# A two-layer graph network with mixtures of experts on one core: value parts read in place, division one stage later, the second mixture summed by expert

## The chip, the cores and the metric

The kernel runs on one core of one Trainium2 chip. The metric is the device time of one execution in microseconds (us). Beside the times of plain runs there is one profiled execution, and all rows of the trace are from it.

## What is computed

The reference, cut to what matters here (x is 2048 x 512, adj 2048 x 2048 of zeros and ones, two layers):

```python
def gat(x, adj, W_seq, a1, a2, W_out, b_out):                    # 16 heads of 32
    seq = (x @ W_seq).reshape(N, H, DH)
    scores = leaky_relu(score1[:, :, None] + score2[:, None, :], 0.2)
    attn = softmax(scores + (1.0 - adj) * -65500.0)
    hidden = einsum('hij,jhd->ihd', attn, seq).reshape(N, D_IN)
    return elu(hidden @ W_out + b_out)
x = x + gat(layernorm(x), adj, ...)
x = x + gated_experts(layernorm(x))          # top 2 of 8, every token served
x = x + graph_product(layernorm(x), adj)     # symmetric normalised adjacency, then adj
# second mixture: top 2 of 8, each expert serves at most cap = 512 token slots
xg = xpad[buf]                               # buf[e, c]: token in slot c of expert e
h = gelu(einsum('ecd,edh->ech', xg, W1) + b1)
out = einsum('ech,ehd->ecd', h, W2) + b2
final = zeros(N + 1, C).at[buf].add(out * w[..., None])
x = x + final[:N]
```

## The kernel before, in words

The program is a row of stages (functions), each a block with one instruction stream per engine: TensorE (PE), VectorE (DVE), ScalarE (ACT), GpSimd (POOL) and SyncE (SP), which issues most DMAs. All engines meet at the end of a block. Within a block only semaphores order the engines. A loop written `Fori` is a jump in the instruction stream of that engine; a Python loop is written out.

**Attention** (`attention`, L497 to L692). The leaky score splits into two cases, score above zero or not. For each head, ACT writes a 0/1 mask of one case for 13 of 16 blocks of 128 rows (L584), DVE writes the other three (L619), and DVE makes an AND of each four blocks with the adjacency `adj8` (L626). For block groups 1 and 3 of four (`SPLIT`), DVE also makes the second mask, adjacency XOR first mask (`below`, L631; one such array per head parity, each of eight blocks). PE multiplies the masks, as fp8 weights, with the value parts: 32 values and a 1 per node, times one of two exponentials, in three bf16 parts that add up to fp32, 33 x 3 = 99 columns per exponential. Per head and half of the nodes, PE runs 16 row blocks times 8 column blocks, and for each a pair of matmuls (L687, L689): 99 and 99 columns in `SPLIT` groups, 198 and 99 in the others. PE's stream is a `Fori` of eight rounds, two heads each. `prepare` (L542) makes the parts of the next head: nine operations on POOL, from the end of the head before (`head`, L595), the first head's on DVE. `combine` (L633), on DVE after each half head, sums the parts out of PSUM (`acc_free`), forms numerator and denominator, takes the reciprocal (L643) and writes the quotient to `seq` (L644). DVE's order is: masks of the next head, groups 0 and 1, combine of half 0, groups 2 and 3, combine of half 1.

**Output projection** (`project_out`). POOL copies each 128-row tile of `seq` (L749, L751), PE turns it and multiplies it with W_out, ACT and DVE finish the rows.

**Second mixture** (`experts_mlp`). `route` has scattered each token's row, at up to two slots, to `sent1` (POOL, L1078). For each of eight experts SP streams eight weight chunks of 1 MB through four buffers (L1540), ACT and DVE split them in two fp32r parts (L1642, L1685), PE runs 192 matmuls up and 192 down (L319 to L321, L1613). `finish` on DVE (L1702) adds the second bias; SP's `store` (L1545) writes the rows to `back1`; POOL loads the bias of the next expert (L1729). SP also loads the residual rows `x3` back at the stage's start (L1555). PE, ACT, DVE and POOL have a `Fori` over the experts.

**Last stage** (`combine_out`). POOL gathers 32 times 128 rows out of `back1` (L1089), DVE adds each times its routing weight to the residual (L1102), and SP writes the output in six DMAs (L1129).

Of the kernel before, what the change touches and what calls it, by code (L numbers as in the profile page):

```python
# [7 lines left out]
BF16 = mybir.dt.bfloat16  # L8
# [8 lines left out]
P = 128  # L17
N = 2048
# [4 lines left out]
DH = D // H  # L23
E = 8
# [100 lines left out]
def constants(nc, k):  # L125

    with ExitStack() as st:
        c = Ctx(nc, st, "const")
        filled, shaped = c.sem("filled"), c.sem("shaped")
        with nc.Block() as block:  # L130
            @block.gpsimd
            def _(pool):
# [17 lines left out]
                pool.wait_ge(shaped, 5)  # L150
# [40 lines left out]
def project_heads(nc, k, x_sb, mean, rstd, w_hi, w_lo, seq, s1, s2, adjT, adj8, adjT_dram, isolated, iso_row):  # L191
# [3 lines left out]
    with ExitStack() as st:  # L195
# [16 lines left out]
        with nc.Block() as block:  # L212
# [24 lines left out]
            def _(act):  # L237
# [7 lines left out]
                def step(t, u, at, left):  # L245
                    if left > 1:
                        high_part(t + 1, (u + 1) % 2)
                    act.wait_ge(summed, START + t + 1)
                    act.copy(seq[:, t, :], out[u][:]).then_inc(copied, 1)
# [179 lines left out]
def softmax_factors(nc, k, s1, s2, ea, eb, g, ns2, big_s2, s1_rows, rowsum, colsum, dinv):  # L429
# [5 lines left out]
    with ExitStack() as st:  # L435
# [8 lines left out]
        topped, maxed, difs, turned, kept, wrote = (c.sem(x) for x in ("topped", "maxed", "difs", "turned", "kept", "wrote"))  # L444
        ch_s, exps, deg_ready, rooted = c.sem("chain"), c.sem("exps"), c.sem("deg_ready"), c.sem("rooted")
        with nc.Block() as block:
# [23 lines left out]
            @block.gpsimd  # L470
            def _(pool):
                pool.wait_ge(topped, 1)
                pool.partition_all_reduce(m[:], top[:], P, RMAX).then_inc(maxed, 1)

# [23 lines left out]
def attention(nc, k, adj8, seq, ea, eb, g, ns2, big_s2, s1_rows, tables):  # L498
# [6 lines left out]
    C1 = DH + 1  # L505
# [11 lines left out]

    def until_used(eng, h, j):
# [5 lines left out]
    with ExitStack() as st:  # L524
# [3 lines left out]
        below = [c.sb(f"below{u}", [P, 4 * len(SPLIT), N], FP8) for u in range(2)]  # L528
        vals = c.sb("vals", [P, NT, 2, C1])
        parts = c.sb("parts", [P, 2, NT, 2, 3, C1], BF16)  # L530
        sums = c.sb("sums", [P, HB, 2 * C1])
        num = c.sb("num", [P, HB, C1])
        inv = c.sb("inv", [P, HB, 1])
# [5 lines left out]
        cleared = c.sem("cleared")  # L539
        passed_p, passed_t = c.sem("passed_pool"), c.sem("passed_pe")  # L540

        LINKS = 9  # L542

        def prepare(ch, h, b):

            for w, e in ((0, ea), (1, eb)):
                f = e[:, :, bass.ds(h, 1)]
                ch.eng.tensor_tensor(vals[:, :, w, 0:DH], seq[:, :, bass.ds(h * DH, DH)],
                                     f.to_broadcast([P, NT, DH]), ALU.mult).then_inc(ch.sem, 1)
                ch.eng.tensor_copy(vals[:, :, w, DH:C1], f).then_inc(ch.sem, 1)  # L550
            ch.n += 4
            ch.hold()
            ch.link(ch.eng.tensor_copy(parts[:, b, :, :, 0, :], vals[:]))
            ch.link(ch.eng.tensor_tensor(vals[:], vals[:], parts[:, b, :, :, 0, :], ALU.subtract))
            ch.link(ch.eng.tensor_copy(parts[:, b, :, :, 1, :], vals[:]))
            ch.link(ch.eng.tensor_tensor(vals[:], vals[:], parts[:, b, :, :, 1, :], ALU.subtract))
            ch.link(ch.eng.tensor_copy(parts[:, b, :, :, 2, :], vals[:]))

        with nc.Block() as block:
            @block.sync  # L560
            def _(sp):
# [11 lines left out]
                sp.wait_ge(cleared, 16 * len(tables))  # L573
# [34 lines left out]
            def _(dve):  # L608
                ch = Chain(dve, ch_v)

                def masks(h, q):
# [15 lines left out]
                    if q in SPLIT:  # L627
                        s = SPLIT.index(q)
                        rest = below[u][:, 4 * s:4 * s + 4, :].rearrange("p t n -> p (t n)").bitcast(I32)
# [3 lines left out]
                def combine(h, half):  # L633
                    n = 2 * h + half
                    dve.wait_ge(half_done, START + n + 1)
                    dve.tensor_reduce(sums[:].rearrange("p b (w c) -> p b w c", w=2),
# [5 lines left out]
                    ch.link(dve.tensor_tensor(num[:], sums[:, :, 0:C1], num[:], ALU.subtract))  # L642
# [1178 lines left out]
```

## Time and profile before

| | us |
|---|---|
| median of 3 runs (2387.06 to 2390.26) | 2389.68 |
| profiled execution, its own time | 2393.24 |
| its span, first to last instruction | 2391.6 |
| PE busy | 1977.8 (83%) |
| DVE busy | 1353.9 (57%) |
| ACT busy | 1053.9 (44%) |
| POOL busy | 528.0 (22%) |

The busy shares are means over stages with different limits, so they say little alone. Attention lies between 189 and 711 us of the span, the output projection between 712 and 788, the second mixture's experts between 1594 and 2332, and the last stage after that. Line numbers L are those of the kernel before.

### The profile page before, as it was taken

The numbers are of one execution on the slowest core, as the hardware profiler recorded it, in microseconds if no ns is written. First come the engines' busy times: TensorE is split into PE (matmuls) and PEld (weight loads), VectorE is DVE, ScalarE is ACT, GpSimd is POOL, SyncE is SP. The second block draws the span as 40 slices with busy tenths as digits, with TensorE's granted clock in tenths as the row PEclk, the third lists the DMA queues.
The fourth block names the chain that finished last, engine by engine and source line by source line (L and its number), as shares of the span: only waits on it lengthen the run. The fifth ranks groups of instructions, "written<-read, shape, count | busy, mean of one in ns | idle before, by whom it ended". The sixth has DMA issues, their size and how long they took to land. (4 is left out here: it accounts for less than half of the span.)

```text
span 2391.6 us, 40088 instructions
## 1 busy us (share of the span) xinstructions
PE 1977.8 (83%) x16165; PEld 1731.8 (72%) x16165; DVE 1353.9 (57%) x1687; ACT 1053.9 (44%) x1050; POOL 528.0 (22%) x365
## 2 busy tenths in 40 slices
PE   4584999999988519999935989729999999999990
PEld 4574999999986219999934878418888888888870
DVE  2667899999968617777669121533334324334323
ACT  4228888888803215555412033215435435435420
POOL 3263455544411050000055500140000000000005
PEclk7696999999999859999968999869999999999995
DMA  7608311110002076777565422245324324324307
GB/s 273 246 0 321 114 38 38 38 38 38 20 22 72 2 284 218 246 251 254 190 220 194 158 75 66 95 168 195 114 83 156 115 89 149 116 95 145 113 15 228
DMA packets 143803, 316.37 MB, mean 132 GB/s; under 512 B 10367, under 2 KB 34047, under 8 KB 139568
## 3 DMA queue, kind: packets, MB, share of 16 engines
q1 hardware_dynamic: 132800, 282.36, 33.5%
q0 software_dynamic: 10880, 32.20, 4.5%
q8 instruction: 98, 1.61, 0.3%
q14 instruction: 25, 0.20, 0.0%
HBM read 243.40 MB, written 74.58 MB: 133 GB/s over the span
## 5 line engine op out<-in xcount | busy, mean ns | idle before, releaser
L687 PE MATMUL attn_acc<-attn_parts,attn_mask 128*128 128x198 bf16 (+1 forms) x4096 | 470.3, 231 | 56.2 <-DVE attn_mask L626 37.6
L687 PEld LDWEIGHTS attn_acc<-attn_parts,attn_mask 128*128 128x128 fp8e4 x4096 | 392.8, 100 | 60.1 <-issue 58.0
L584 ACT ACTIVATE attn_mask<-attn_s_row,gat_big_s 128x2048 fp8e4<-128x2048 f32 x208 | 395.1, 1987 | 72.1 <-PE attn_acc L689 58.4
L689 PE MATMUL attn_acc<-attn_parts,gat_adj 128*128 128x99 bf16 x2048 | 286.8, 213 | 0.0
L1685 DVE TENSOR_TENSOR moe_w_lo<-moe_raw,moe_w_hi 128x2048 fp32r<-128x2048 f32 x64 | 146.7, 2293 | 232.8 <-ACT moe_w_hi L1642 232.8
L1642 ACT CAST moe_w_hi<-moe_raw 128x2048 fp32r<-128x2048 f32 x64 | 122.1, 1908 | 221.1 <-PE moe_y_ps L1613 192.0
L689 PEld LDWEIGHTS attn_acc<-attn_parts,gat_adj 128*128 128x128 fp8e4 x2048 | 205.2, 100 | 0.0
L319 PE MATMUL moe_h_ps<-moe_x_hi,moe_w_hi 128*128 128x512 f32 x512 | 199.3, 389 | 1.6 <-DVE moe_x_lo L1690 1.6
L1613 PE MATMUL moe_y_ps<-moe_w_hi,moe_h_hi 128*128 128x512 f32 x512 | 200.0, 391 | 0.0
L1613 PE MATMUL moe_y_ps<-moe_w_hi,moe_h_lo 128*128 128x512 f32 x512 | 199.3, 389 | 0.0
L1613 PE MATMUL moe_y_ps<-moe_w_lo,moe_h_hi 128*128 128x512 f32 x512 | 199.2, 389 | 0.0
L321 PE MATMUL moe_h_ps<-moe_x_hi,moe_w_lo 128*128 128x512 f32 x512 | 199.2, 389 | 0.0
L320 PE MATMUL moe_h_ps<-moe_x_lo,moe_w_hi 128*128 128x512 f32 x512 | 199.2, 389 | 0.0
L689 PE MATMUL attn_acc<-attn_parts,attn_below 128*128 128x99 bf16 x2048 | 194.7, 209 | 0.0
L689 PEld LDWEIGHTS attn_acc<-attn_parts,attn_below 128*128 128x128 fp8e4 x2048 | 187.2, 96 | 0.0
L626 DVE TENSOR_TENSOR attn_mask<-attn_mask,gat_adj 128x2048 int32<-128x2048 int32 x64 | 170.1, 2658 | 17.6 <-ACT attn_mask L584 15.6
L1695 DVE TENSOR_TENSOR moe_h_lo<-moe_hf,moe_h_hi 128x512 fp32r<-128x512 f32 x128 | 87.7, 689 | 149.9 <-ACT moe_h_hi L1657 149.9
L1488 PE MATMUL sym_acc<-diffuse_z_hi,sym_s 128*128 128x512 f32 x256 | 105.0, 410 | 62.1 <-DVE diffuse_z_lo L1428 61.2
L1729 POOL DMA_DIRECT2D moe_b_row<-in_L_ffn_b_dram x8 | 4.4, 550 | 656.6 <-DVE moe_y L1702 650.3
L1654 ACT ACTIVATE moe_hf<-moe_h_ps,moe_b_col 128x512 f32<-128x512 f32 x128 | 88.0, 688 | 116.6 <-PE moe_h_ps L321 116.3
L1078 POOL DMA_INDIRECT sent<-one_seq,all_put_at x64 | 64.6, 1009 | 255.7 <-DVE all_put_at L1041 171.2
L319 PEld LDWEIGHTS moe_h_ps<-moe_x_hi,moe_w_hi 128*128 128x128 f32 x512 | 96.1, 188 | 21.7 <-issue 1.8
(284 smaller groups left out, 4546.7 us busy)
## 6 DMA issues: line engine op xcount, KB each, us to landing
moe_raw<-in_L_ffn_W_dram SPq DMA_DIRECT2D x64, 1024.0 KB, 5.2
moe_wg<-in_L_ffn_w_gate_dram SPq DMA_DIRECT2D x23, 768.0 KB, 6.3
moe_wu<-in_L_ffn_w_up_dram SPq DMA_DIRECT2D x23, 768.0 KB, 7.9
moe_wd<-in_L_ffn_w_down_dram SPq DMA_DIRECT2D x23, 768.0 KB, 9.4
adj_a<-in_adj_dram SPq DMA_DIRECT2D x16, 1024.0 KB, 4.8
attn_s_row<-s_rows SPq DMA_DIRECT2D x16, 1024.0 KB, 4.7
sym_a<-in_adj_dram SPq DMA_DIRECT2D x32, 512.0 KB, 4.3
sent<-all_zeros SPq DMA_DIRECT2D x1, 11776.0 KB, 38.2
```

Of the source, the lines that this page charges most:

```text
L319: pe.matmul(out, ah, bh, start=(j == 0), stop=False)
L320: pe.matmul(out, ah, bl, start=False, stop=False)
L321: mm = pe.matmul(out, al, bh, start=False, stop=(j == n - 1))
L584: act.activation(mask[u][:, j, :], s1_row[:, u, :], ACT.Sigmoid, bias=big_s2[:, j, h:h + 1], scale=BIG, saturate=False).then_inc(stepped, 1)
L626: dve.tensor_tensor(four, four, at, ALU.bitwise_and).then_inc(masked, 1)
L687: pe.matmul(o[:, 0:first], mask[u][:, j, cols], both[:, 0:first], start=(j == 0 and b % 2 == 0), stop=(j == NT - 1), skip_group_check=True)
L689: mm = pe.matmul(o[:, 3 * C1:6 * C1], second, both[:, 3 * C1:6 * C1], start=False, stop=(j == NT - 1), skip_group_check=True)
L1488: pe.matmul(acc[b][:], lhs, z_hi[:, j, :], start=(j == 0), stop=False)
L1613: mm = pe.matmul(y_ps[s][:], a[n * MC + m][:, s * P:(s + 1) * P], b[(NC + n) % 2][:, m, :], start=(n == 0 and m == 0 and q == 0), stop=(n ...
L1642: act.copy(w_hi[n % 2][:], raw[:, n % R]).then_inc(w_high, 1)
L1654: act.activation(hf[:, m % 2, :], h_ps[m % 2][:], ACT.Gelu, bias=b1_col[:, bass.ds(e, 1), n * MC + m]).then_inc(act_done, 1)
L1685: dve.tensor_tensor(w_lo[n % 2][:], raw[:, n % R], w_hi[n % 2][:], ALU.subtract).then_inc(w_low, 1)
```

## The change

- **Value parts.** `vals` becomes a double-buffered fp32 array of three parts. PE reads as bf16 the upper half of each 32-bit word (`high`), every second bf16 in memory, where it read the packed array `parts`. Part 2 is part 1 less its upper half, part 3 likewise. `seq` has 33 words per head, the last a 1 that POOL writes in `softmax_factors`. `prepare` has four operations where it had nine.
- **Division.** `combine` writes numerator and denominator to `seq`, without reciprocal and product. `project_out` begins with one reciprocal of all 16 x 16 denominators per partition on DVE, and POOL's copy of a tile becomes a product with it.
- **Second masks.** `below` is three buffers of four row blocks for all heads; a mask waits (`flip_used`) until PE has passed the one three before it.
- **PE's stream in attention** is written out for 16 heads; the `Fori` goes.
- **Second mixture.** The residual is kept in `total` in DRAM. POOL scatters 8-byte tags (token, weight) to the experts' slots in 32 DMAs at the stage's start, loads each expert's tags, and after `finish`, which now also multiplies by the weight, adds the four groups of 128 rows to `total` by accumulating indirect DMAs, each after the one before has landed. In the last expert SP copies `total` to `out` in four DMAs between the weight chunks, after the adds of expert 6; POOL gathers the rows that expert 7 will change into `base`; PE's last chunk runs group by group (`last_chunk`); DVE forms the finished rows, and POOL scatters them into `out`. DVE's and POOL's streams over the experts are written out. `store`, the load of `x3`, `back1` and the stage `combine_out` go.

The core of the diff:

```diff
+        below = c.sb("below", [P, 3, 4, N], FP8)
+        vals = c.sb("vals", [P, 2, NT, 2, 3, C1])
+        high = vals[:].bitcast(BF16).rearrange("p u t w s (c z) -> p u t w s c z", z=2)[:, :, :, :, :, :, 1]
...
+    def flip_used(f):
+        h, last = f // len(SPLIT), 4 * SPLIT[f % len(SPLIT)] + 3
+        return (mask_used, h * (NT - 1) + last + 1) if last < NT - 1 else (half_done, START + 2 * (h + 1))
...
-            ch.link(ch.eng.tensor_copy(parts[:, b, :, :, 0, :], vals[:]))
-            ch.link(ch.eng.tensor_tensor(vals[:], vals[:], parts[:, b, :, :, 0, :], ALU.subtract))
-            ch.link(ch.eng.tensor_copy(parts[:, b, :, :, 1, :], vals[:]))
-            ch.link(ch.eng.tensor_tensor(vals[:], vals[:], parts[:, b, :, :, 1, :], ALU.subtract))
-            ch.link(ch.eng.tensor_copy(parts[:, b, :, :, 2, :], vals[:]))
+            for s in range(2):
+                ch.link(ch.eng.tensor_tensor(vals[:, b, :, :, s + 1, :], vals[:, b, :, :, s, :], high[:, b, :, :, s, :],
+                                             ALU.subtract))
...
-                    ch.link(dve.reciprocal(inv[:], num[:, :, DH:C1]))
-                    ch.link(dve.tensor_tensor(seq[:, half * HB:(half + 1) * HB, h * DH:(h + 1) * DH], num[:, :, 0:DH],
-                                              inv[:].to_broadcast([P, HB, DH]), ALU.mult))
+                    dve.tensor_tensor(seq[:, half * HB:(half + 1) * HB, h, :], sums[:, :, 0:C1], num[:], ALU.subtract).then_inc(combined, 1)
...
-                with pe.Fori(0, H // 2) as i:
-                    for v in range(4):
+                for h in range(H):
+                    u = h % 2
+                    for half in range(2):
...
+                dve.reciprocal(inv[:], hid[:, :, :, DH:C1]).then_inc(inverted, 1)
...
                 for n in range(R, 2 * NC):
                     sp.wait_ge(w_low, 2 * NC * (E - 1) + n - R + 1)
                     chunk(E - 1, n)
-                store(E - 1)
-                sp.wait_ge(stored, 16 * (E + 1))
-                sp.wait_ge(x_back, 64)
+                    if n == R:
+                        sp.wait_ge(added, 16 * CT * (E - 1))
+                    q = n - R
+                    sp.dma_start(out[512 * q:512 * q + 512, :].rearrange("(p t) d -> p (t d)", p=P),
+                                 total[512 * q:512 * q + 512, :].rearrange("(p t) d -> p (t d)", p=P)).then_inc(copied, 16)
...
+                    for s in range(CT):
+                        pool.wait_ge(y_done, START + CT * e + s + 1)
+                        if CT * e + s:
+                            pool.wait_ge(added, 16 * (CT * e + s))
+                        pool.indirect_dma_start(out=total, out_offset=bass.IndirectOffsetOnAxis(ap=token[:, e % 2, s:s + 1], axis=0),
+                                                in_=y[:, s, :], in_offset=None, compute_op=ALU.add).then_inc(added, 16)
```

How the instructions move, at three places.

PE, the end of a round of two heads in attention, before (`attn_parts` are the value parts, L662 is the loop):

```order
L687 MATMUL attn_acc<-attn_parts,attn_mask 128x99
L689 MATMUL attn_acc<-attn_parts,attn_below 128x99
L662 REGISTER_ALU
L662 COMPARE_AND_BRANCH
L559 UNCONDITIONAL_BRANCH
L823 UNCONDITIONAL_BRANCH
L831 MATMUL outp_xT<-all_ident,outp_tile 128x128 x4
```

and PE at the end of attention in the change, the only branches that are left there:

```order
L694 MATMUL attn_acc<-attn_vals,attn_mask 128x99
L696 MATMUL attn_acc<-attn_vals,attn_below 128x99
L564 UNCONDITIONAL_BRANCH
L840 UNCONDITIONAL_BRANCH
L848 MATMUL outp_xT<-all_ident,outp_tile 128x128 x4
```

The compare-and-branch that closed each round is gone; the first operand is the fp32 array.

POOL, the preparation of one head (the last), before:

```order
L548 TENSOR_TENSOR attn_vals<-one_seq,gat_ea 128x16x32
L550 COPY attn_vals<-gat_ea 128x16
L548 TENSOR_TENSOR attn_vals<-one_seq,gat_eb 128x16x32
L550 COPY attn_vals<-gat_eb 128x16
L553 CAST attn_parts<-attn_vals 128x32x33
L554 TENSOR_TENSOR attn_vals<-attn_vals,attn_parts 128x1056
L555 CAST attn_parts<-attn_vals 128x32x33
L556 TENSOR_TENSOR attn_vals<-attn_vals,attn_parts 128x1056
L557 CAST attn_parts<-attn_vals 128x32x33
L559 UNCONDITIONAL_BRANCH
```

and in the change:

```order
L556 TENSOR_TENSOR attn_vals<-one_seq,gat_ea 128x16x33
L556 TENSOR_TENSOR attn_vals<-one_seq,gat_eb 128x16x33
L561 TENSOR_TENSOR attn_vals<-attn_vals 128x32x33 x2
L564 UNCONDITIONAL_BRANCH
L103 ISA
```

Two copies and three casts are gone; the four element-wise operations of two inputs stay.

SP, the last expert of the second mixture, before:

```order
L1557 COMPARE_AND_BRANCH
L1540 DMA moe_raw<-in_L_ffn_W_dram 128x4x512 x4
L1545 DMA back<-moe_y 128x4x512
L1531 UNCONDITIONAL_BRANCH
L1124 UNCONDITIONAL_BRANCH
```

and in the change, where the first copy waits for the adds of expert 6:

```order
L1548 COMPARE_AND_BRANCH
L1539 DMA moe_raw<-in_L_ffn_W_dram 128x4x512
L1567 DMA out_dram<-total 16x16384
L1539 DMA moe_raw<-in_L_ffn_W_dram 128x4x512
L1567 DMA out_dram<-total 16x16384
L1539 DMA moe_raw<-in_L_ffn_W_dram 128x4x512
L1567 DMA out_dram<-total 16x16384
L1539 DMA moe_raw<-in_L_ffn_W_dram 128x4x512
L1567 DMA out_dram<-total 16x16384
```

Three of the last four weight chunks now stand behind a copy of 1 MB from DRAM to DRAM on the same queue.

## Rows read from the trace of the kernel before

**Rows 1.** Busy by stretch: us, PE, PEld, DVE, ACT, POOL (instructions), clock, DMA:

```profile
402.72:464.35 61.63, 58.21 (x1025) 57.89 (x1025) 60.60 (x39) 49.53 (x27) 31.29 (x19) 0.97 0.10 37
...
1700.00:2332.00 632.00, 623.45 (x2789) 515.14 (x2787) 235.11 (x223) 267.50 (x309) 3.80 (x7) 1.00 0.33 111
...
2332.00:2392.00 60.00, 0.00 (x0) 0.00 (x0) 23.74 (x32) 0.00 (x0) 32.90 (x32) 0.50 0.78 228
```

**Rows 2.** PE in attention: start, us, instruction [idle before <-releaser]:

```profile
278.34 0.33 PE L687 MATMUL attn_acc<-attn_parts,attn_mask 128*128 128x198 bf16 x1 [3.21 <-issue]
...
402.72 0.24 PE L687 MATMUL attn_acc<-attn_parts,attn_mask 128*128 128x198 bf16 x1 [3.33 <-issue]
...
707.20 0.21 PE L689 MATMUL attn_acc<-attn_parts,attn_below 128*128 128x99 bf16 x1
```

**Rows 3.** Timeline of PE inside a round, at the turns of two row blocks:

```profile
432.56 0.25 PE L687 MATMUL attn_acc<-attn_parts,attn_mask 128*128 128x198 bf16 x1
...
436.70 0.21 PE L687 MATMUL attn_acc<-attn_parts,attn_mask 128*128 128x99 bf16 x1
...
439.61 0.25 PE L687 MATMUL attn_acc<-attn_parts,attn_mask 128*128 128x198 bf16 x1
```

**Rows 4.** Timeline of DVE, two combinations of half heads:

```profile
379.95 2.18 DVE L641 TENSOR_TENSOR attn_num<-attn_sums,gat_g 128x264 f32<-128x264 f32 x1
...
383.65 2.05 DVE L644 TENSOR_TENSOR one_seq<-attn_num,attn_inv 128x256 f32<-128x256 f32 x1
...
396.43 0.43 DVE L641 TENSOR_TENSOR attn_num<-attn_sums,gat_g 128x264 f32<-128x264 f32 x1
...
397.36 0.20 DVE L643 RECIPROCAL attn_inv<-attn_num 128x8 f32<-128x8 f32 x1
...
397.60 0.42 DVE L644 TENSOR_TENSOR one_seq<-attn_num,attn_inv 128x256 f32<-128x256 f32 x1
```

**Rows 5.** Timeline of POOL, preparing one head, in the same stretch:

```profile
374.98 1.07 POOL L548 TENSOR_TENSOR attn_vals<-one_seq,gat_eb 128x512 f32 x1
...
378.44 1.10 POOL L553 CAST attn_parts<-attn_vals 128x1056 bf16<-128x1056 f32 x1 [0.17 <-POOL attn_vals L550]
...
379.72 2.12 POOL L554 TENSOR_TENSOR attn_vals<-attn_vals,attn_parts 128x1056 f32<-128x1056 f32 x1 [0.19 <-POOL attn_parts L553]
...
383.29 2.13 POOL L556 TENSOR_TENSOR attn_vals<-attn_vals,attn_parts 128x1056 f32<-128x1056 f32 x1 [0.19 <-POOL attn_parts L555]
```

**Rows 6.** Timeline at the end: the last matmul, the last sum:

```profile
2328.84 0.39 PE L1613 MATMUL moe_y_ps<-moe_w_hi,moe_h_lo 128*128 128x512 f32 x1
...
2387.96 0.75 DVE L1102 SCALAR_TENSOR_TENSOR one_seq<-get_y,all_weight,one_seq 128x512 f32<-128x512 f32 x1 [0.27 <-DMA get_y<-back,all_get_from]
```

**Rows 7.** Timeline of POOL, the last of 32 scatters of rows:

```profile
1588.13 0.97 POOL L1078 DMA_INDIRECT sent<-one_seq,all_put_at  x1 [0.31 <-issue]
```

**Rows 8.** DMA issues: count, KB each, median us from issue to landing:

```profile
moe_raw<-in_L_ffn_W_dram SPq DMA_DIRECT2D x64, 1024.0 KB, 5.2
...
moe_b_row<-in_L_ffn_b_dram POOLq DMA_DIRECT2D x8, 256.0 KB, 7.5
...
sent<-one_seq,all_put_at POOLq DMA_INDIRECT x64, 2.7
```

**Rows 9.** The page's costliest groups, the load of the second bias:

```profile
L1729 POOL DMA_DIRECT2D moe_b_row<-in_L_ffn_b_dram x8 | 4.4, 550 | 656.6 <-DVE moe_y L1702 650.3
```

**Rows 10.** Timelines of DVE and ACT where an expert begins:

```profile
1707.58 1.28 DVE L1695 TENSOR_TENSOR moe_h_lo<-moe_hf,moe_h_hi 128x512 fp32r<-128x512 f32 x2
...
1709.28 0.69 ACT L1654 ACTIVATE moe_hf<-moe_h_ps,moe_b_col 128x512 f32<-128x512 f32 x1 [1.37 <-PE moe_h_ps L321]
```

**Rows 11.** Timelines of DVE and ACT around the last expert:

```profile
2246.38 2.48 DVE L1702 TENSOR_TENSOR moe_y<-moe_y_ps,moe_b_row 128x512 f32<-128x512 f32 x4
...
2287.00 1.91 ACT L1642 CAST moe_w_hi<-moe_raw 128x2048 fp32r<-128x2048 f32 x1
```

**Rows 12.** Timeline of PE in the output projection, second tile:

```profile
723.44 1.11 PE L831 MATMUL outp_xT<-all_ident,outp_tile 128*128 128x128 f32 x4 [9.35 <-DVE outp_w_lo L779]
```

More of the change, by code:

```diff
@@ L23 @@
 DH = D // H
+C1 = DH + 1
 E = 8
@@ L681, in _ @@
                                 o = acc[half][:, b, 0:6 * C1]
-                                if q in SPLIT:
-                                    first, second = 3 * C1, below[u][:, 4 * SPLIT.index(q) + j % 4, cols]
+                                if f is not None:
+                                    first, second = 3 * C1, below[:, f % 3, j % 4, cols]
                                 else:
                                     first, second = 6 * C1, adj8[:, j, cols]
-                                pe.matmul(o[:, 0:first], mask[u][:, j, cols], both[:, 0:first],
-                                          start=(j == 0 and b % 2 == 0), stop=(j == NT - 1), skip_group_check=True)
+                                mm = pe.matmul(o[:, 0:first], mask[u][:, j, cols], both[:, 0:first],
+                                               start=(j == 0 and b % 2 == 0), stop=(j == NT - 1), skip_group_check=True)
                                 mm = pe.matmul(o[:, 3 * C1:6 * C1], second, both[:, 3 * C1:6 * C1],
@@ L905, in _ @@
                 def _(pool):
+                    for q in range(TOPK):
+                        pool.iota(tag_of[:, q, :, 0], pattern=[[P, NT]], base=0, channel_multiplier=1,
+                                  allow_small_or_imprecise_dtypes=True).then_inc(token_set, 1)
                     for g in range(NG):
@@ L1495, in _, with experts_mlp @@
                     pe.sem_inc(used, 1)
-def experts_mlp(nc, k, x_sb, table, W1, b1, W2, b2, returned, x_from):
+def experts_mlp(nc, k, table, put_at, tag_of, tags, W1, b1, W2, b2, total, out):
     MC = D // P
@@ L1621, in expert @@
                     for n in range(NC):
-                        down_chunk(e, n)
+                        if last and n == NC - 1:
+                            last_chunk()
+                        else:
+                            down_chunk(e, n)
                         if n == 1 and not last:
@@ L1718, in expert_ @@
                             w_part(e + 1, n - NC + 2)
-                    finish(e)
-                with dve.Fori(0, E - 1) as e:
-                    expert_(e, False)
-                expert_(E - 1, True)
+                        if n == 0:
+                            take_tokens(e)
+                    if last:
+                        finish_last()
+                    else:
+                        finish(e)
+                for e in range(E):
+                    expert_(e, e == E - 1)
```

225 lines of the change are left out of this document (134 added, 91 removed).

## Prediction

> **What bounds the kernel now.** I read the busy time by stretch first, then the timelines of PE, DVE and POOL in the stretches that the change touches, then the table of DMA issues. Times on the trace are us from the span's start.
>
> In attention a steady round (two heads) takes 61.63 us; in it PE is busy 58.21 us and DVE 60.60 us [rows 1]. Two engines stand near the limit, so both must be followed. PE's own work is short of the round: a block group of 32 pairs takes 4.14 us with 198 and 99 columns (432.56 to 436.70) and 2.91 us with 99 and 99 (436.70 to 439.61) [rows 3]. A head has two halves with two groups of each kind, 2 x (2 x 4.14 + 2 x 2.91) = 28.2 us, and a round 56.4. The missing 5.2 us sit at the loop's jump: PE idles 3.2 to 3.3 us before the first matmul of a round and the profile names no releaser there [rows 2]; the other 1.9 us are the slower matmuls behind it, seen as a granted clock of 0.97 over the round [rows 1]. DVE, with 30.3 us busy per head, would hold PE up by itself if PE lost its gap.
>
> DVE's load is partly not its own. The same product of 264 elements takes 0.43 us at 396.43 and 2.18 us at 379.95; the quotient takes 0.42 us and 2.05 us [rows 4]. In the slow cases POOL is preparing parts: its subtraction runs from 379.72 to 381.84 and the product ends right behind it; the next runs from 383.29 to 385.42 [rows 5].
>
> In the second mixture's experts PE is busy 623.45 of 632 us [rows 1]: PE-bound, everything else hidden. In the last 60 us PE does nothing, while DVE (23.74) and POOL (32.90) sum up rows [rows 1]: pure tail after the last matmul [rows 6].
>
> **The change, part by part.**
>
> *PE in attention.* With the loop written out the 5.2 us per round go, if nobody else is late. PE begins the second round at 278.34 after 3.21 us of idling, so it was done with two heads at 275.1. From there 14 heads at 28.2 us end at 669.9, against 707.4 now [rows 2, 3]: **minus 37.5 us**. The first two heads I leave as they are. `combine` is two small operations shorter behind the last half: 0.20 + 0.42 us [rows 4], minus 0.6.
>
> *The half-word read.* No row shows PE reading every second bf16. Bounds: nothing at all, and a doubled time per column. I take nothing, because the experts' matmuls, which read words of four bytes in the f32 layout, cost 623.45/2789 = 0.224 us for 512 columns, 0.44 ns each [rows 1, 6], and the pairs here 0.129 us for 297, also 0.44 ns [rows 3]; the other end is a rival below.
>
> *DVE in attention.* Gone are two reciprocals and two quotients a head, at least 2 x (0.20 + 0.42) = 1.2 us [rows 4], so 29.1 busy at most. POOL's nine operations become four: the two products (1.07 us for one undisturbed) and two subtractions (2.12 and 2.13) [rows 5], 6.4 us where the nine need about 10 (three casts of 1.10 and two copies more). The stretch seen in two operations is (2.18 - 0.43) + (2.05 - 0.42) = 3.4 us, and more lies on their neighbours; with 36% less of POOL's work I take 1.6 us off (36% of some 4.5). DVE then needs 27.5 us busy plus some 0.5 us between its instructions (1.03 us idle per round, [rows 1]) = 28.0: just under PE's 28.2. If POOL's four block DVE as long as the nine did it is 29.6, my upper end; the lower end, no stretch at all, is below PE and changes nothing.
>
> The Trainium skill weighs against this change here: "SBUF — State Buffer", section "Who interferes with whom", says that a DVE operation with two SBUF inputs shares a read interface with GpSimd's reads and that whoever comes first blocks the other fully. The trace agrees in that 2.18 us ends right behind POOL's subtraction [rows 4, 5]. By that rule all four remaining operations of POOL would still add to DVE, and DVE, not PE, would set the head; by the rows that is the 29.6 us above.
>
> *The second masks* with three buffers: group 3 of head h+1 waits until PE has passed group 1 in the second half of head h, about 7 us after the half began (4.14 + 2.91, [rows 3]). DVE reaches that mask only behind `combine` of the first half and two masks, so later: nothing. If DVE ran ahead, it would lose time that it has.
>
> *Output projection.* The reciprocal of 256 numbers costs between 0.20 us and 32 times that [rows 4], and POOL's product 1.07 us [rows 5] instead of a copy. At the start PE waits until 723.44 for the weights [rows 12], 11 us after the stage began, which covers both. Later POOL's longer operation presses on DVE: 0 to 8 us, I take plus 1.
>
> *Start of the second mixture.* 32 scatters of tags on POOL, at 0.97 + 0.31 us each [rows 7], take 41 us and then two loads of some 7.5 us [rows 8]. DVE asks for the tags half-way through expert 0, some 55 us after the stage began: hidden. Their packets share the DMA engines with the first rows: 0 to 3 us, plus 1; without the loads of the residual there is less traffic.
>
> *Per expert.* An expert lasts 90 us or a little more (650.3 us of POOL's waiting in seven, [rows 9]). `finish` gets four multiplications; four bias adds take 2.48 us [rows 11], I take the same as the upper end. Then the first low part begins at 1710.1 instead of 1707.6, the third GELU (1709.28 now, [rows 10]) at 1710.7 instead, and ends at 1711.4; the group it waited for ended by 1709.3, the next ends 12 matmuls of 0.224 us later, at 1712.0, and only then PE needs that bank: hidden, but close. What `finish` queues behind itself is only that.
>
> *The accumulating scatters.* No row shows one. Nearest is the plain scatter, 2.7 us to land [rows 8]; reading and adding in DRAM I take 5.4, and as the far end 15, twice the slowest 256 KB transfer of that queue (7.5). Four in a row, with issue, take 4 x (1.28 + 5.4) = 27 us, within an expert: hidden. In the last expert SP waits for them before three weight chunks. `finish` of expert 6 begins at 2246.38 [rows 11], so its first rows are ready at 2249.5, and the adds are in at 2276. A copy and a chunk, 5.2 us each if the copy costs what a chunk costs [rows 8], make it 2287, where ACT casts that part now (2287.00, [rows 11]); PE needs it three chunks of 48 matmuls before the end, 2329.2 - 3 x 48 x 0.224 = 2297, less some 4 for the cast (1.91) and the low part. So 2293 is early enough: hidden up to 7.0 us per add, and 4 us for each us beyond.
>
> *The tail.* The last matmul ends at 2329.2 [rows 6]. Now come one sum of 0.75 us [rows 6], an issue of 0.31 + 0.97 [rows 7], and 2.7 us of landing [rows 8]: 2334.0, against the span's 2391.6: **minus 57.6 us**. The gathers of `base` and the copies lie before the last matmul.
>
> **Sum:** -37.5 - 0.6 + 1 + 1 - 57.6 = -93.7 on the profiled execution's own 2393.24, so 2299.5. That execution was 3.6 us above the median of the runs, so I forecast **2296 us**.
>
> **The rivals.**
>
> 1. *DVE stays the bound* at 29.6 us a head. For: 60.60 of 61.63 us busy now. Against: five fewer operations on POOL and two fewer per half on DVE. 14 x (29.6 - 28.2) = 20 us more: 2316.
> 2. *PE's gap is not the jump* and stays, since a written-out stream must be fetched too, or the masks arrive at the same moment. Then only the tail pays: 2296 + 37.5 = 2333.5. Against: within a round 1024 matmuls pass without idling.
> 3. *The adds are late* in the last expert. At 15 us each PE waits 4 x (15 - 7.0) = 32 us: 2328. For: nothing in the trace prices the add.
> 4. *Slower: the half-word read costs.* Place: every attention matmul. Price: 28.2 us per head doubled, 16 x 28.2 = 451 us: 2747. It turns the sign where a head takes 93.7/16 = 5.9 us, or 21%, more than 28.2. Against: the 4-byte streams.
>
> **How the numbers follow.** Forecast 0.62, rival 1 0.20, rival 2 0.06, rival 3 0.08, rival 4 0.04. The likeliest alone spans 2286 (none of the added costs, a shorter landing) to 2306. The range runs from 2286 to 2335 and takes in rivals 1 to 3, so only rival 4 and stray cases stay out. Faster by over 0.2% (4.8 us, about what a measurement of this kernel can tell) 0.95, within 0.01, slower 0.04.
>
> **What would show it.** Right: in attention PE without an idle stretch between heads from 278 on, granted clock 1.00, 28.2 us a head, and its last matmul near 670; pair pitch still 0.129 and 0.091 us; the span's end some 5 us behind the last matmul; expert periods unchanged. Rival 1 would show PE waiting for the masks of DVE every head; rival 2 an idle PE released by nothing; rival 3 PE waiting in the last expert for the low part of a weight chunk; rival 4 a pitch of twice the size. The forecast is wrong if attention ends after 690 or the tail takes over 15 us.

## The result, and the profile after

| us | before | changed |
|---|---|---|
| median of the runs in this comparison (4 each) | 2389.97 | 2330.45 (2326.06 to 2334.09) |
| ratio to before, 95% interval | | 0.975 (0.9728 to 0.9771) |
| profiled execution | 2393.24 | 2330.49 |
| its span | 2391.6 | 2328.7 |
| PE busy | 1977.8 (83%) | 1987.6 (85%) |
| DVE busy | 1353.9 (57%) | 1286.3 (55%) |
| POOL busy | 528.0 (22%) | 488.1 (21%) |

The change is 59.5 us faster; 2296 had been forecast, 93.7 us below the median of before. The time lies inside the range that was given (2286 to 2335), near its upper end, so a third of the expected gain has to be looked for. Line numbers L are now those of the kernel that is shown.

**Attention.** The busy time of the changed kernel by stretch (us; PE, PEld, DVE, ACT, POOL with instructions; granted clock; DMA share; GB/s), first for two heads in the steady part, which is the stretch that answers to [rows 1], then one for the output projection, and the tail:

```profile
442.50:501.20 58.70, 58.70 (x1027) 58.70 (x1025) 52.92 (x32) 49.44 (x27) 12.17 (x8) 1.00 0.10 38
...
727.00:748.00 21.00, 18.80 (x89) 14.36 (x88) 20.66 (x33) 5.53 (x10) 5.77 (x6) 1.00 0.00 1
...
2320.30:2328.70 8.40, 0.00 (x0) 0.00 (x0) 0.75 (x1) 0.00 (x0) 0.97 (x1) 0.71 0.01 0
```

PE is busy for all of 58.70 us at full clock (1.00 of 2.4 GHz): the idle stretch and the slow matmuls at the loop's jump are gone. DVE has 5.8 us to spare in two heads and POOL needs 12.17 us where it needed 31.29. Yet two heads take 58.7 us and not the 56.4 that were forecast. The timeline of PE at the turns of the row blocks shows why (start, us, instruction):

```profile
446.94 0.25 PE L694 MATMUL attn_acc<-attn_vals,attn_mask 128*128 128x198 bf16 x1
...
451.27 0.21 PE L694 MATMUL attn_acc<-attn_vals,attn_mask 128*128 128x99 bf16 x1
...
454.30 0.25 PE L694 MATMUL attn_acc<-attn_vals,attn_mask 128*128 128x198 bf16 x1
```

32 pairs with 198 and 99 columns take 4.33 us and 32 pairs with 99 and 99 columns 3.03 us, against 4.14 and 2.91 in [rows 3], with no idling in either. A pair costs 0.135 and 0.095 us instead of 0.129 and 0.091. The turns of the last head, during which POOL prepares nothing, are as long (4.33 and 3.03 us), so it is not POOL's work beside PE that costs this.

**Where PE still idles in attention** (start, us, instruction, [idle before <-releaser]), and its last matmul:

```profile
274.89 0.26 PE L694 MATMUL attn_acc<-attn_vals,attn_mask 128*128 128x198 bf16 x1 [1.29 <-DVE attn_sums L649]
...
283.83 0.26 PE L694 MATMUL attn_acc<-attn_vals,attn_mask 128*128 128x198 bf16 x1 [1.45 <-DVE attn_mask L635]
...
289.84 0.21 PE L694 MATMUL attn_acc<-attn_vals,attn_mask 128*128 128x99 bf16 x1 [1.52 <-DVE attn_below L642]
...
606.21 0.26 PE L694 MATMUL attn_acc<-attn_vals,attn_mask 128*128 128x198 bf16 x1 [1.25 <-issue]
...
690.95 0.21 PE L696 MATMUL attn_acc<-attn_vals,attn_below 128*128 128x99 bf16 x1
```

The last matmul ends at 691.2, not at 669.9 as forecast and not at 707.4 as before [rows 2].

**The tail.** The last sums and scatters on DVE and POOL, from the timeline of the end:

```profile
2320.36 0.75 DVE L1730 SCALAR_TENSOR_TENSOR moe_y<-moe_y_ps,moe_tag,moe_base 128x512 f32<-128x512 f32 x1 [1.97 <-PE moe_y_ps L1606]
2321.91 0.97 POOL L1789 DMA_INDIRECT out_dram<-moe_y,moe_token  x1 [1.74 <-DVE moe_y L1730]
```

The last matmul ends at 2320.3 and the span at 2328.7. So 8.4 us stand where 62.4 stood (2391.6 less 2329.2, [rows 6]): 54.0 us gained, 57.6 forecast.

**The accumulating scatters** are in the table of DMA issues (count, median us from issue to landing; the gathers of the earlier sum and the last scatters behind them):

```profile
total<-moe_y,moe_token POOLq DMA_INDIRECT x28, 6.5
...
moe_base<-total,moe_token POOLq DMA_INDIRECT x4, 3.5
out_dram<-moe_y,moe_token POOLq DMA_INDIRECT x4, 2.1
```

6.5 us stand against the 5.4 taken, under the 7.0 from which they were to hurt. The 6.5 count from the start of the issue, to which the prediction added another 1.28 us; the four adds of expert 6 begin 6.2 us apart on average, where 6.7 had been taken. In the last expert PE waits for nobody.

### The profile page after: what moved, and what is told of

It is laid out like the page before. It is cut to its first block and busy times, and to the rows that moved or that the text cites. A ratio compares the mean times of both kernels' runs of the same rounds, so it can differ in the third digit from the quotient of the medians.

```text
span 2328.7 us, 39446 instructions
## 1 busy us (share of the span) xinstructions
PE 1987.6 (85%) x16165; PEld 1741.8 (75%) x16165; DVE 1286.3 (55%) x1627; ACT 1053.9 (45%) x1050; POOL 488.1 (21%) x338
## 5 line engine op out<-in xcount | busy, mean ns | idle before, releaser
L694 PE MATMUL attn_acc<-attn_vals,attn_mask 128*128 128x198 bf16 (+1 forms) x4096 | 474.4, 229 | 35.2 <-DVE attn_mask L635 26.0
L694 PEld LDWEIGHTS attn_acc<-attn_vals,attn_mask 128*128 128x128 fp8e4 x4096 | 393.0, 98 | 37.1 <-issue 33.7
L696 PE MATMUL attn_acc<-attn_vals,gat_adj 128*128 128x99 bf16 x2048 | 283.4, 208 | 0.0
L696 PE MATMUL attn_acc<-attn_vals,attn_below 128*128 128x99 bf16 x2048 | 202.2, 210 | 0.0
L696 PEld LDWEIGHTS attn_acc<-attn_vals,gat_adj 128*128 128x128 fp8e4 x2048 | 196.3, 96 | 0.0
L696 PEld LDWEIGHTS attn_acc<-attn_vals,attn_below 128*128 128x128 fp8e4 x2048 | 194.1, 96 | 0.0
L1618 PE MATMUL moe_y_ps<-moe_w_hi,moe_h_hi 128*128 128x512 f32 x496 | 193.6, 390 | 0.0
L1618 PE MATMUL moe_y_ps<-moe_w_hi,moe_h_lo 128*128 128x512 f32 x496 | 193.0, 389 | 0.0
L1778 POOL DMA_INDIRECT total<-moe_y,moe_token x28 | 64.2, 2294 | 553.6 <-DVE moe_y L1717 454.0
L325 PEld LDWEIGHTS moe_h_ps<-moe_x_hi,moe_w_lo 128*128 128x128 f32 x512 | 96.5, 188 | 20.2
```

Of the source, the lines that this page charges most:

```text
L325: mm = pe.matmul(out, al, bh, start=False, stop=(j == n - 1))
L694: mm = pe.matmul(o[:, 0:first], mask[u][:, j, cols], both[:, 0:first], start=(j == 0 and b % 2 == 0), stop=(j == NT - 1), skip_group_check ...
L696: mm = pe.matmul(o[:, 3 * C1:6 * C1], second, both[:, 3 * C1:6 * C1], start=False, stop=(j == NT - 1), skip_group_check=True)
L1618: mm = pe.matmul(y_ps[s][:], a[n * MC + m][:, s * P:(s + 1) * P], b[(NC + n) % 2][:, m, :], start=(n == 0 and m == 0 and q == 0), stop=(n ...
```

## The experiments

**1. Only the loop written out.** The kernel before, with PE's attention loop written out:

```diff
-                with pe.Fori(0, H // 2) as i:
-                    for v in range(4):
-                        u, half, n, h = v // 2, v % 2, 4 * i + v, 2 * i + v // 2
-                        pe.wait_ge(acc_free, n + 1)
+                for h in range(H):
+                    u = h % 2
+                    for half in range(2):
+                        pe.wait_ge(acc_free, 2 * h + half + 1)
```

> The kernel before with one edit: PE's attention loop of two heads is written out for all 16 heads. Values stay packed bf16, POOL keeps nine operations, the division and the tail stay as they were. Theory 1 (the jump made the gap, DVE is close behind): the idle 3.2 to 3.5 us per round and the slow matmuls behind it go, but DVE, 30.3 us busy a head, takes over: a head lasts 29.6 to 30.6 instead of 30.8, attention's last matmul near 695 to 704 instead of 707.4, total 2378 to 2387. The pair pitch stays 0.130 and 0.091 us. Theory 2 (a written-out stream slows PE, by which the changed kernel's 0.135 and 0.094 would come): the pitch rises to 0.135 and 0.094 here too. Theory 3 (the gap is not the jump): PE still idles 3 us between rounds with no releaser.

Measured: 2389.62 us (10 runs, 2386.65 to 2396.2) against 2391.49 (15 runs); ratio 1.0003 (0.9989 to 1.0017): nothing that can be measured, and short of theory 1's 2378 to 2387. In the profiled execution (2387.29) attention's last matmul ends at 701.9, 5.5 us earlier than before, inside theory 1's 695 to 704. PE's idle stretches moved from the jump to DVE's second masks; these are all of them between 291 and 700 that are longer than 0.5 us:

```profile
382.15 0.24 PE L683 MATMUL attn_acc<-attn_parts,attn_mask 128*128 128x99 bf16 x1 [4.35 <-DVE attn_below L631]
...
475.16 0.24 PE L683 MATMUL attn_acc<-attn_parts,attn_mask 128*128 128x99 bf16 x1 [6.04 <-DVE attn_below L631]
...
565.41 0.20 PE L683 MATMUL attn_acc<-attn_parts,attn_mask 128*128 128x99 bf16 x1 [3.06 <-DVE attn_below L631]
...
626.80 0.20 PE L683 MATMUL attn_acc<-attn_parts,attn_mask 128*128 128x99 bf16 x1 [3.27 <-DVE attn_below L631]
```

From 440 to 501 us DVE is busy 59.96 of 61.0. The pair pitch is 0.130 and 0.091 us, so a written-out stream does not slow PE: theory 2 falls. (The edit also drops PE's increments of the semaphore `passed_t`; these stood inside the rounds too, where PE did not idle.)

**2. Packed parts in the changed kernel.** Two products, two casts and two subtractions on POOL; PE reads neighbouring half-words:

```diff
-            for s in range(2):
-                ch.link(ch.eng.tensor_tensor(vals[:, b, :, :, s + 1, :], vals[:, b, :, :, s, :], high[:, b, :, :, s, :], ALU.subtract))
+            ch.link(ch.eng.tensor_copy(parts[:, b, :, :, 0, :], vals[:]))
+            ch.link(ch.eng.tensor_tensor(vals[:], vals[:], parts[:, b, :, :, 0, :], ALU.subtract))
+            ch.link(ch.eng.tensor_copy(parts[:, b, :, :, 1, :], vals[:]))
+            ch.link(ch.eng.tensor_tensor(parts[:, b, :, :, 2, :], vals[:], parts[:, b, :, :, 1, :], ALU.subtract))
...
-                            both = high[:, u, j].rearrange("p w s c -> p (w s c)")
+                            both = parts[:, u, j].rearrange("p w s c -> p (w s c)")
```

> The changed kernel with one edit: the three value parts are again packed bf16 tiles (two products, two casts, two subtractions on POOL, the second of which writes bf16), so PE reads neighbouring half-words; written-out loop, moved division, three second masks and the new tail stay. Theory 1 (reading every second half-word costs 4% per column): pitch back to 0.130 and 0.091 us, a head 28.2 to 28.4 instead of 29.4, attention's last matmul near 675 instead of 691, total near 2314. Theory 2 (the written-out stream is the slow one): pitch stays 0.135 and 0.094, total 2330. Theory 3 (DVE becomes the bound through POOL's two casts): pitch back, but PE waits for masks, a head 28.8 to 29.4, total 2320 to 2330.

Measured: 2317.56 us (5 runs, 2314.3 to 2319.28), ratio 0.9692 (0.9678 to 0.9707), whose interval lies wholly below that of the changed kernel. It is faster than both kernels. The turns of PE, and the busy time of two heads:

```profile
451.59 0.25 PE L695 MATMUL attn_acc<-attn_parts,attn_mask 128*128 128x198 bf16 x1
...
455.74 0.21 PE L695 MATMUL attn_acc<-attn_parts,attn_mask 128*128 128x99 bf16 x1
...
458.64 0.25 PE L695 MATMUL attn_acc<-attn_parts,attn_mask 128*128 128x198 bf16 x1
```

```profile
443.00:499.50 56.50, 56.50 (x1031) 56.50 (x1027) 55.60 (x31) 49.52 (x27) 29.22 (x12) 1.00 0.10 39
```

4.15 and 2.90 us for 32 pairs, as before the change, so 8 x 7.05 = 56.4 us for two heads; attention's last matmul ends at 679.0, 12.2 us earlier than in the changed kernel. The pitch alone would give 16; some 3 are lost again in the third head, where PE waits 4.34 us for DVE's second mask instead of 1.52. Theory 1 holds: the step of two half-words is what PE pays for. The price on the other side shows too: POOL is busy 29.22 us in two heads instead of 12.17, and DVE 55.60 of 56.5. In the steady part it is just fast enough.

**3. Packed parts in the loop.** As experiment 2, with PE's `Fori` over two heads put back, and two full sets of second masks:

```diff
-        below = c.sb("below", [P, 3, 4, N], FP8)
+        below = [c.sb(f"below{u}", [P, 4 * len(SPLIT), N], FP8) for u in range(2)]
...
-                for h in range(H):
-                    u = h % 2
-                    for half in range(2):
+                with pe.Fori(0, H // 2) as i:
+                    for v in range(4):
```

> The kernel with packed parts, with PE's attention loop of two heads put back (and two full sets of second masks, as in the kernel before, since three buffers do not repeat every two heads). DVE and POOL are as light as in the written-out one. Theory 1 (the jump makes the gap): 3.2 to 3.5 us idle before each round and slower matmuls behind it, a round 61.6 us, attention's last matmul near 707, total near 2346. Theory 2 (the gap came from a late DVE or POOL): with the lighter DVE the gap shrinks below 1 us and attention ends before 685.

Measured: 2351.6 us (4 runs, 2343.18 to 2357.93), ratio 0.9849 (0.9829 to 0.9869). The gaps are back at every jump, here two of seven (3.19 to 3.89 us), and one round's busy time:

```profile
400.35 0.24 PE L696 MATMUL attn_acc<-attn_parts,attn_mask 128*128 128x198 bf16 x1 [3.89 <-issue]
...
462.08 0.32 PE L696 MATMUL attn_acc<-attn_parts,attn_mask 128*128 128x198 bf16 x1 [3.52 <-issue]
```

```profile
462.00:523.40 61.40, 58.16 (x1024) 57.83 (x1024) 55.96 (x31) 49.16 (x27) 26.41 (x13) 0.97 0.10 37
```

DVE is busy 55.96 of 61.4 us, so it is not what PE waits for; the profile names no releaser at any of the seven jumps. Attention ends at 704.8. Theory 1 holds: the jump makes the gap, and the clock of 0.97 over the round comes with it.

The trace of PE's instruction queue shows the jump itself (instruction, count: shortest/median/longest in ns, first and last start), here and in the kernel before, and last the jump of the loop over the experts there:

```profile
L671 PEldq COMPARE_BRANCH  x8: 83/3350/3934, 272.5 to 703.9; - x8
```

```profile
L662 PEldq COMPARE_BRANCH  x8: 83/3408/3622, 274.3 to 706.5; - x8
...
L1627 PEldq COMPARE_BRANCH  x7: 76/208/228, 1696.9 to 2238.1; - x7
```

The eighth of attention's branches, which leaves the loop, takes 0.08 us; the seven that jump back take 3.3 to 3.9 us, as long as PE idles. So PE waits for its own branch, also at the three of the seven jumps in the kernel before for which the profile names DVE's mask as the releaser.

The three runs and the two kernels show how the parts act together. Attention's last matmul ends at 707.4 in the kernel before, 701.9 with the loop written out alone, 704.8 with the lighter DVE and POOL alone, 679.0 with both, and 691.2 with both and the half-word read. Each is one execution: the attention of experiment 2 runs again in experiment 5 and ends at 683.2 there, that of the changed kernel again in experiments 4 and 6, at 688.8 and 689.0, so a few us of such a difference are scatter.

**4. A copy in the output projection.** The changed kernel, with POOL copying:

```diff
-                    pool.tensor_tensor(tile[:, u, :].rearrange("p (h d) -> p h d", d=DH),
-                                       hid[:, bass.ds(t, 1), :, 0:DH].rearrange("p t h d -> p (t h) d"),
-                                       inv[:, bass.ds(t, 1)].rearrange("p t h c -> p (t h) c").to_broadcast([P, H, DH]),
-                                       ALU.mult).then_inc(staged, 1)
+                    pool.tensor_copy(tile[:, u, :].rearrange("p (h d) -> p h d", d=DH),
+                                     hid[:, bass.ds(t, 1), :, 0:DH].rearrange("p t h d -> p (t h) d")).then_inc(staged, 1)
```

> The changed kernel, but POOL copies the numerators into the tile of the output projection instead of multiplying them by the reciprocal (the reciprocal is still made, nobody reads it, so the division is left out). Theory 1 (the product takes longer and presses on DVE): the output projection, from the last attention matmul to its own last matmul 77.6 us in the changed kernel and 74.4 before, goes back to 74 to 75. Theory 2 (it is the wider rows of 33 that cost): it stays at 77 to 78.

Measured: one run of 2322.01 us; from the end of attention's last matmul to the start of the projection's own it takes 73.8 us (688.78 to 762.59), against 77.7 in the changed kernel (691.16 to 768.89) and 74.4 before. Theory 1 holds. The row that pays is DVE's minimum with zero. In the changed kernel, from the timelines of DVE and POOL:

```profile
728.38 1.05 POOL L756 TENSOR_TENSOR outp_tile<-one_seq,outp_inv 128x512 f32 x1 [3.27 <-PE outp_xT L848]
728.79 0.92 DVE L809 TENSOR_SCALAR outp_neg<-outp_z 128x512 f32<-128x512 f32 x1
```

With the copy:

```profile
731.37 0.62 POOL L756 COPY outp_tile<-one_seq 128x512 f32 x1 [3.22 <-PE outp_xT L846]
731.81 0.46 DVE L807 TENSOR_SCALAR outp_neg<-outp_z 128x512 f32<-128x512 f32 x1
```

DVE bounds this stage (20.66 of 21 us busy), so the 0.05 to 0.5 us by which the longer POOL operation holds up this row in most tiles are paid. Over all 16 tiles it takes 11.1 us in the changed kernel and 8.0 with the copy, while DVE's other rows there are as long in both: 3.1 of the 3.9 us.

**5. One operation less on DVE there.** Experiment 2, with the minimum made by ACT, which is busy 5.53 of 21 us:

```diff
-                    dve.wait_ge(biased, START + t + 1)
-                    dve.tensor_scalar(neg[:, u, :], z[:, u, :], 0.0, None, ALU.min).then_inc(negated, 1)
...
+                    act.wait_ge(biased, START + t + 1)
+                    act.activation(neg[:, u, :], z[:, u, :], ACT.Relu, scale=-1.0).then_inc(negated, 1)
                     act.wait_ge(negated, t + 1)
-                    act.activation(e[:, u, :], neg[:, u, :], ACT.Exp).then_inc(exped, 1)
+                    act.activation(e[:, u, :], neg[:, u, :], ACT.Exp, scale=-1.0).then_inc(exped, 1)
```

> The kernel with packed parts, and in the output projection the minimum with zero of each tile taken from DVE: ACT makes relu(-z) and then exp of its negative, the same numbers. In the changed kernel DVE is busy 20.66 of 21 us there, a tile takes 3.8 us, and the minimum next to POOL's product takes 0.9 us of it every second time, 0.5 otherwise. Theory 1 (DVE is the bound there): a tile falls to PE's own 3.2 us (12 matmuls of 0.225 and 4 transposes of 0.11), 7 to 10 us less, total 2307 to 2311 against the 2317.6 of packed parts. Theory 2 (ACT becomes the bound, its two functions in turn cost more than their 0.63 us): a tile takes 4 us or more, total 2320 or more.

Measured: 2311.01 us (5 runs, 2307.37 to 2315.75), ratio 0.966 (0.9645 to 0.9675), the fastest of all. The projection takes 72.2 us by the same two marks, 4.8 less than the 77.0 of experiment 2. Theory 1 holds in its direction, with less in this stage than its 7 to 10 us: a tile takes 3.4 us, not PE's own 3.2. In the steady stretch both engines stand at the limit (PE 19.88, DVE 19.79 of 20 us):

```profile
715.00:735.00 20.00, 19.88 (x96) 15.72 (x95) 19.79 (x31) 10.44 (x18) 6.31 (x6) 1.00 0.00 1
```

POOL's product now falls beside another row of DVE, the one that takes up the exponential (L826, `outp_e`): it takes 13.5 us over the 16 tiles, and 10.8 in experiment 2. The other 1.7 us of the 6.5 between the two medians lie outside this stage and were not looked into.

**6. The adds made late.** The changed kernel; each accumulating scatter of expert 6 is issued twice, and SP's first copy waits for all eight:

```diff
-                        sp.wait_ge(added, 16 * CT * (E - 1))
+                        sp.wait_ge(added, 16 * CT * E)
...
                                                 in_=y[:, s, :], in_offset=None, compute_op=ALU.add).then_inc(added, 16)
+                        if e == E - 2:
+                            pool.wait_ge(added, 16 * (CT * e + 2 * s + 1))
+                            pool.indirect_dma_start(out=total, out_offset=bass.IndirectOffsetOnAxis(ap=token[:, e % 2, s:s + 1], axis=0),
+                                                    in_=y[:, s, :], in_offset=None, compute_op=ALU.add).then_inc(added, 16)
```

> The changed kernel, but each of the four accumulating scatters of expert 6 is issued twice, one after the other has landed (the rows of that expert count twice in the sum). In the changed kernel these four run from 2241.0 to 2265.8, 6.2 us each, and PE never waits in the last expert. Theory 1 (the third rival's mechanism, with slack to spare): the adds end at 2290.6; a copy and a weight chunk of 5.2 us each put the sixth chunk's cast at 2301, where it may begin at 2284 at the latest, so PE idles about 17 us in the last expert, waiting for the low part of a weight chunk, and the total is near 2347. Theory 2 (the adds are hidden whatever they take, since chunks do not wait behind the copies): no change, 2330.

Measured: 2340.67 us (2 runs, 2338.5 and 2342.84), 10 us more than the changed kernel. The eight adds run from 2234.94 to SP's first copy at 2280.22, 5.7 us each, and the wait is where theory 1 put it (PE, ACT and SP's queue):

```profile
2280.22 0.63 SPq L1567 DMA_DIRECT2D out_dram<-total  x1
```

```profile
2288.94 1.90 ACT L1650 CAST moe_w_hi<-moe_raw 128x2048 fp32r<-128x2048 f32 x1 [16.93 <-DMA moe_raw<-in_L_ffn_W_dram]
```

```profile
2293.22 0.80 PE L1618 MATMUL moe_y_ps<-moe_w_hi,moe_h_hi 128*128 128x512 f32 x1 [11.70 <-DVE moe_w_lo L1693]
```

The mechanism of the third rival is real; only its size was less than theory 1 had it. The eight adds took 45.3 us, not 49.6, and from the first copy to the cast of the weight chunk behind it pass 8.7 us, not 10.4. In the changed kernel the four adds took 24.8 us, from the first add to SP's first copy:

```profile
2241.04 3.16 POOL L1778 DMA_INDIRECT total<-moe_y,moe_token  x1 [64.85 <-DVE moe_y L1717]
...
2265.84 0.63 SPq L1567 DMA_DIRECT2D out_dram<-total  x1
```

Here they took 20.5 more, and PE lost 11.7. So 8.8 us were to spare, 2.2 for each add: the point from which adds hurt is 24.8/4 + 2.2 = 8.4 us from one add to the next. The prediction's 7.0 with the 1.28 us of issue that it counts beside it makes 8.3: its slack was right.

**7. Padded rows.** The changed kernel with the values of a row tile in 832 bytes, not 792:

```diff
-        vals = c.sb("vals", [P, 2, NT, 2, 3, C1])
+        room = c.sb("vals", [P, 2, NT, 208])
+        vals = room[:, :, :, 0:6 * C1].rearrange("p u t (w s c) -> p u t w s c", w=2, s=3)
...
```

> The changed kernel with the 198 words of values of each row tile padded to 208 words (832 bytes, a multiple of 64), still read as every second half-word; the numerator is made in place to find the room. Theory 1 (the 4% per column come from rows that begin off a boundary): the pair pitch falls from 0.135 to 0.130 us and attention ends near 677. Theory 2 (they come from the step of two half-words itself): the pitch stays 0.135 and 0.094, attention ends near 690.

Measured: one run of 2326.03 us. The turns of PE:

```profile
452.05 0.25 PE L695 MATMUL attn_acc<-attn_vals,attn_mask 128*128 128x198 bf16 x1
...
456.35 0.21 PE L695 MATMUL attn_acc<-attn_vals,attn_mask 128*128 128x99 bf16 x1
...
459.36 0.25 PE L695 MATMUL attn_acc<-attn_vals,attn_mask 128*128 128x198 bf16 x1
```

4.30 and 3.01 us, where the changed kernel has 4.33 and 3.03 and packed parts 4.15 and 2.90. Attention ends at 688.2. Theory 2 holds: where a row begins explains at most a sixth of it.

## Why the prediction was right, and where it was not

The prediction was right in sign and in its main mechanisms: PE as the bound of attention once the jump is gone, the tail gone, the adds hidden. Its sum promised 31 us too much on the profiled execution (2330.49 against 2299.5). That the time still lies in the range is luck: the range reached up to 2335 to take in rivals 1 to 3, and none of them came. By the time alone one would have read rival 3 (2328) or rival 2 (2333.5). What brought it there is a mild form of rival 4, which was given 0.04 and left outside the range. Two of the prediction's own signs failed with it: attention was to end by 690 and ended at 691.2 (within scatter of that mark), and the pair pitch was to stay at 0.129 and 0.091 us. The terms, each from the trace of the changed kernel:

| term | forecast, us | measured, us |
|---|---|---|
| attention's last matmul | -37.5 | -16.2 |
| output projection, with the shorter `combine` | +0.4 | +3.3 |
| from there to the first expert matmul | +1 | +2.7 |
| the experts to the last matmul | 0 | +1.3 |
| the tail | -57.6 | -54.0 |
| sum | -93.7 | -62.9 |

*The half-word read* is the step that failed: "I take nothing, because the experts' matmuls, which read words of four bytes in the f32 layout" cost 0.44 ns a column too. Those read neighbouring words, so they priced a wide element and not a step. Experiment 2 prices the step: 4.33 + 3.03 against 4.15 + 2.90 us for 64 pairs, 4%, or 29.35 us a head (58.70 for two) where 28.2 were taken. Over 14 heads that is 16 of the 21 us that attention is short of the forecast. The rival with its place there was named, but with a doubled read as its only price, and the range between nothing and a doubling was not used for the sum.

*PE's gap at the jump* was right: it went with the loop, and experiment 3 shows that it stays with the loop when DVE is light and that it is the branch itself that takes the time. *DVE* was right too: 27.5 us busy a head forecast for the changed kernel, 26.5 measured (52.92 for two), so the first rival did not come. It looks like it by its time alone (29.6 a head against 29.35), and who waits tells the two apart: here DVE waits for PE, 2.4 to 2.5 us a head in front of the reduction. The forecast had POOL's work fall by 36%, from about 10 us a head; by [rows 1] it was 15.6 (31.29 for two), and it fell by 61%, to 6.1. The blocking by POOL is still there. From the timelines of DVE and POOL, an AND beside a subtraction, and the next one without:

```profile
459.35 4.08 DVE L635 TENSOR_TENSOR attn_mask<-attn_mask,gat_adj 128x2048 int32<-128x2048 int32 x1
...
464.66 2.29 DVE L635 TENSOR_TENSOR attn_mask<-attn_mask,gat_adj 128x2048 int32<-128x2048 int32 x1
```

```profile
459.32 1.96 POOL L561 TENSOR_TENSOR attn_vals<-attn_vals 128x1056 f32<-128x1056 f32 x1 [0.18 <-POOL attn_vals L561]
```

That is the rule of the Trainium skill ("SBUF — State Buffer", section "Who interferes with whom"), and the trace agrees with it; the 29.6 us a head that the prediction drew from it were too much, the sum by rows was nearer.

*"The first two heads I leave as they are"* held (done at 273.6, forecast 275.1). What it left out is the third: DVE, still behind after the start, makes PE wait 1.29 + 1.45 + 1.52 = 4.3 us. The old gap had given it that time: in experiment 3, with the gap back, these waits do not occur. Another 1.6 us (1.25 and 0.35, no releaser) fall at 606 to 611, while the DMA engines are busier than anywhere in the steady part (0.65 from 600 to 620) with what SP writes behind its last row of scores, the tags and the spare rows. All seven runs with these writes have such a gap, 0.25 to 2.3 us long and 9.8 to 11.2 us behind the second issue; the kernel before and experiment 1, without them, have none there. Packets of instructions on their own DMA queue take 4.09 and 2.29 us in this stretch, where those from 442.5 to 501.2 take 0.9 to 1.2. That PE waits for these is argued, not tested.

*Output projection*: "0 to 8 us, I take plus 1" was 3.3; the cause was the one named, and experiment 4 isolates it. *Start of the second mixture*: "0 to 3 us, plus 1" was 2.7, of which 1.4 are the first rows landing later (PE waits 9.31 us for them, 7.91 before). The same stretch (831.0 us in the changed kernel, 828.3 before) takes 825 to 831 in the other runs with the new second mixture, so the 2.7 are within scatter. *The experts*: 90.16 us a period against 90.20 before; the 1.3 us lie in the first expert, whose first matmuls run at a granted clock of 0.50 (1600.28 to 1602.00), the lower of TensorE's two levels, and take 0.63 us each, where before it was 1.00 and they took 0.39. *The tail*: the sum cost what was taken and the issue with the wait before it 0.5 us more, but 5.8 us pass from the end of the last issue to the end of the span, and 2.7 were taken. The scatter itself lands 2.1 us after the start of its issue, at 2324.0. What lasts is POOL's closing instruction of the block, in its instruction queue:

```profile
L1531 POOLq DRAIN  x1: 6825/6825/6825, 2321.7 to 2321.7; - x1
```

It ends at 2328.5, and the span 0.2 us behind it. What it waits for after the landing is open.

The 3.6 us taken off to reach the median were not there: the changed kernel's profiled execution lies on its median.

## What to carry to other kernels

When two engines stand within a few per cent of the limit, neither relief is worth much alone (5.5 and 2.6 us here, hardly more than scatter) and both together are worth 24 to 28; price them as a pair. A layout that saves another engine's copies is paid by the engine that reads it, at each read: with PE as the bound, 4% on 8192 matmuls cost 12.9 us more than POOL's casts, which in the steady part nobody waited for. When a price has no row, look for the row with the same access pattern, not the one with the same element size, and let a price between the ends into the sum.

## What the runs showed of the hardware

- A matmul whose moving operand is every second bf16 costs about 0.02 ns more per column: 0.135 against 0.130 us for 297 columns, 0.095 against 0.091 for 198. The Trainium skill, "Advanced Engine Details and Errata", section "SBUF Cachelines", says that two accesses to a 16-byte line are enough for full speed; with four here the read would be free. The runs differ, so the measurement decides; the cause is open.
- A jump back in PE's stream takes 3.3 to 3.9 us at the loop of attention, whose body has 1024 matmuls, and 0.21 us at the loop of the experts, whose body has some 400 (the lines are in experiment 3). At the first PE idles as long as the branch lasts. Across the second it does not idle; in the kernel before, the last matmul of the first expert and the first of the second:

```profile
1700.60 0.39 PE L1613 MATMUL moe_y_ps<-moe_w_hi,moe_h_lo 128*128 128x512 f32 x1
1700.83 0.39 PE L319 MATMUL moe_h_ps<-moe_x_hi,moe_w_hi 128*128 128x512 f32 x1
```

  The Trainium skill, "Advanced Engine Details and Errata", section "Control Flow Timing", gives some 108 ns for a compare-and-branch; neither jump agrees, and the measurement decides. The DMA queue of instructions moves 9 packets of 16 KB in the round from 402.72 to 464.35 and none from 1700 to 2260, so the long jump goes with a body that is fetched again in each round. That the branch waits for that fetch is argued; no run here tests it.
- POOL and DVE hold each other up in both directions. Beside the busier DVE of experiment 2 the two products of one head on POOL, of the same shape, take 1.19 and 3.15 us, where both take 1.1 in the changed kernel:

```profile
480.25 1.19 POOL L556 TENSOR_TENSOR attn_vals<-one_seq,gat_ea 128x528 f32 x1 [12.95 <-PE attn_acc L697]
481.40 3.15 POOL L556 TENSOR_TENSOR attn_vals<-one_seq,gat_eb 128x528 f32 x1
```
